# Deformable layers: the first offsets from four pixel rows, chunk 1 convolved from the stack, first reads issued by ScalarE, first hats in three pieces

## The chip, the cores and the metric

The kernel runs on one core of a Trainium2 chip. The metric is device time in microseconds of one execution: the kernel before took 4140.04 us, the median of three runs (4137.9 to 4140.67).

## The reference

Four residual stages work on x of shape (4, 32, 64, 64): an attention, an aggregation, a dynamic convolution, and seven deformable layers. Each stage adds its result to x. The change touches the last stage alone. One deformable layer is:

```python
def _layer(x, ow, ob, dw, g, b):
    offset = _conv2d(x, ow, ob)              # 3x3 convolution, 32 -> 18 channels
    y = _deform_conv2d(x, offset, dw)        # bilinear samples at 9 moved taps, then 32 x 32 x 9
    mean = y.mean(axis=(0, 2, 3))
    var = y.var(axis=(0, 2, 3))
    yn = (y - mean[None, :, None, None]) * lax.rsqrt(var + EPS)[None, :, None, None]
    return jax.nn.relu(g[None, :, None, None] * yn + b[None, :, None, None])

out_1 = L(1, L(0, x)); out_2 = L(4, x); out_sum_1 = out_1 + out_2
out_1 = L(3, L(2, out_sum_1)); out_2 = L(5, out_sum_1); out_3 = L(6, out_sum_1)
return out_1 + out_2 + out_3
```

## The kernel before

All activations lie as 128 partitions (4 images x 32 channels) by 64 x 64 pixels, in two padded tiles (`d_pad`). The layers run one after another in the order 0, 4, 1, 2, 5, 6, 3; the program's names carry the layer (e1s_... belongs to layer 1). Each layer runs `window_sample` (L1316), then a branch for far offsets that this input does not enter, then the normalisation.

`window_sample` cuts the image into 16 rows of 16 tiles of 4 x 4 pixels. Around each tile lies a window of 10 x 12 pixels; the windows stand in a DRAM table (`windows_scratch`). Layers 0, 1, 2 and 3 are "fresh": their input is new, so they write that table first. Layers 4, 5 and 6 read the table that is there. Instead of gathering, the kernel makes for each pixel and tap a row of weights over the window: a hat function of the row offset times a hat function of the column offset. A matmul of window and weights then gives the samples.

The stages of a layer, and the engine of each:

- PE convolves the offsets (`convolve`, L1448), 512 pixels (a chunk, two tile rows) at a time: nine taps of 512 columns, each seen as two passes in the trace. Chunks 0 to 2 are convolved like this at the start. Chunks 3 to 7 come inside the sweeps, from `stack`, a copy of the input with the three horizontal taps stacked in partitions, which POOL loads by 12 DMAs a chunk.
- ScalarE adds the bias and puts the offsets into `y` (`keep_conv`, L1580).
- SP and POOL store them to DRAM and read them back turned, so that taps and pixels lie in partitions (`offa`). The ninth tap goes another way: VectorE spreads it (`spread_last_tap`), PE turns it (`turn_last_tap`), VectorE keeps it (`keep_last_tap`, `offb`). This is done for parts of the image, `PARTS`, given in tile rows.
- VectorE makes the hats of a tile row (`shift`, `make_hats`) and the products of row and column hats (`products_b` for the ninth tap, `products_a` for four tiles of the other eight).
- PE turns the products (`turn`), ScalarE copies them (`keep_weights`), PE selects (`select`), ScalarE copies the samples (`keep_samples`), and PE multiplies by the layer's weights (`multiply`).

A sweep is one tile row; there are 17, since three taps of the last row reach one further. The order on each engine is written out by hand; PE runs two turns ahead of its selects. The engines meet by semaphores. A queue issues in order, so a DMA that waits holds up what is behind it on its issuing engine. The lines that matter on SP, in their order, are:

```python
store_offsets(0)
if fresh: ...                      # the table: three stores
load_offsets(0)
if fresh: sp.wait_ge(stored, 16 * 3)
for i in range(2): load_windows(i)
store_offsets(1)
load_offsets(1)
```

VectorE begins with `spread_last_tap(0)`, the table copies, `keep_last_tap(0)`, `shift(0)`, `make_hats(0)`, and then goes through the sweeps.

## Time and profile before

| | |
|---|---|
| median of three runs | 4140.04 us |
| the profiled execution | 4133.46 us, span 4131.7 us |
| PE busy | 3212.2 us (78%) |
| VectorE busy | 2924.6 us (71%) |
| ScalarE busy | 1834.3 us (44%) |
| POOL busy | 301.5 us (7%) |
| mean granted clock of TensorE | 0.887 |

The shares are means over four stages. The deformable layers fill the span from about 1298 us to its end, some 400 us each. In the rows further down, PE is TensorE's matmuls, PEld its weight loads, DVE is VectorE, ACT ScalarE, SPq and POOL the engines that issue DMAs. In brackets behind an instruction stands the idle time of its engine ahead of it, and what ended that.

### The profile page before, as it was taken

Reading aid. Unit: us, or ns where it says so; the run is one execution under the profiler, and the core shown is the slowest. Engines: PE = TensorE matmul, PEld = TensorE weight load, DVE = VectorE, ACT = ScalarE, POOL = GpSimd, SP = SyncE. Lnnn points to the kernel's source line nnn. Section 1 sums busy time; section 2 is a strip of 40 time slices with the busy share of each in tenths; the row PEclk is TensorE's granted clock in tenths of the full one; section 3 lists DMA queues with packets and bytes.
Section 4 is the critical chain, followed back from the end, with each engine's and each line's share of the span. In section 5 each row is a group of like instructions: output and inputs, shape, how many; then the busy total and the mean of one; then the engine's idle time right before and its main releaser. Section 6 shows DMA issues by size and latency. Waiting matters only on the chain. (4 is left out here: it accounts for less than half of the span.)

```text
span 4131.7 us, 87431 instructions
## 1 busy us (share of the span) xinstructions
PE 3212.2 (78%) x37273; PEld 2362.4 (57%) x37273; DVE 2924.6 (71%) x3681; ACT 1834.3 (44%) x2892; POOL 301.5 (7%) x513
## 2 busy tenths in 40 slices
PE   1478885402555999799979997999799879988997
PEld 1255553001233777477757774777477747766775
DVE  5888885667785778377747774777568657865785
ACT  1244454001001556355635663556356535654564
POOL 0000000000102200120011001100210021002100
PEclk6688887756777999899989998999899989999998
DMA  4000001035002321242123213321331133114311
GB/s 121 1 2 2 2 2 44 5 78 119 6 0 69 78 69 56 41 94 58 49 70 85 66 41 80 79 63 40 65 88 54 36 77 82 52 33 100 80 51 49
DMA packets 149391, 225.98 MB, mean 55 GB/s; under 512 B 118656, under 2 KB 123476, under 8 KB 132530
## 3 DMA queue, kind: packets, MB, share of 16 engines
q1 hardware_dynamic: 133746, 183.74, 17.6%
q0 software_dynamic: 15232, 36.29, 4.0%
q8 instruction: 313, 5.13, 0.5%
q14 instruction: 100, 0.82, 0.1%
HBM read 157.63 MB, written 24.83 MB: 44 GB/s over the span
## 5 line engine op out<-in xcount | busy, mean ns | idle before, releaser
L514 PE MATMUL a_lg_ps<-a_rmat,a_strings 96*128 96x512 f32 x256 | 160.7, 777 | 79.7 <-DVE top_x L593 46.4
L1703 DVE TENSOR_TENSOR e4s_wta<-e4s_hats 128x640 f32<-128x640 f32 x204 | 154.7, 818 | 34.6 <-PE e4s_turn_ps L1501 34.6
L1703 DVE TENSOR_TENSOR e0s_wta<-e0s_hats 128x640 f32<-128x640 f32 x204 | 154.7, 818 | 34.4 <-PE e0s_turn_ps L1501 34.4
L1703 DVE TENSOR_TENSOR e5s_wta<-e5s_hats 128x640 f32<-128x640 f32 x204 | 154.7, 819 | 34.4 <-PE e5s_turn_ps L1501 34.4
L1703 DVE TENSOR_TENSOR e2s_wta<-e2s_hats 128x640 f32<-128x640 f32 x204 | 154.7, 819 | 34.3 <-PE e2s_turn_ps L1501 34.3
L1703 DVE TENSOR_TENSOR e1s_wta<-e1s_hats 128x640 f32<-128x640 f32 x204 | 154.7, 818 | 34.4 <-PE e1s_turn_ps L1501 34.4
L1703 DVE TENSOR_TENSOR e3s_wta<-e3s_hats 128x640 f32<-128x640 f32 x204 | 154.7, 819 | 34.3 <-PE e3s_turn_ps L1501 34.3
L1703 DVE TENSOR_TENSOR e6s_wta<-e6s_hats 128x640 f32<-128x640 f32 x204 | 154.7, 819 | 34.3 <-PE e6s_turn_ps L1501 34.3
L1599 ACT COPY e1s_wsel<-e1s_turn_ps 120x1024 f32<-120x1024 f32 x136 | 135.7, 1018 | 56.9 <-PE e1s_turn_ps L1501 56.9
L1599 ACT COPY e2s_wsel<-e2s_turn_ps 120x1024 f32<-120x1024 f32 x136 | 135.7, 1018 | 56.6 <-PE e2s_turn_ps L1501 56.6
L1599 ACT COPY e0s_wsel<-e0s_turn_ps 120x1024 f32<-120x1024 f32 x136 | 135.7, 1018 | 56.2 <-PE e0s_turn_ps L1501 56.1
L1599 ACT COPY e4s_wsel<-e4s_turn_ps 120x1024 f32<-120x1024 f32 x136 | 135.6, 1018 | 55.8 <-PE e4s_turn_ps L1501 55.7
L1599 ACT COPY e6s_wsel<-e6s_turn_ps 120x1024 f32<-120x1024 f32 x136 | 135.7, 1019 | 55.7 <-PE e6s_turn_ps L1501 55.7
L1599 ACT COPY e5s_wsel<-e5s_turn_ps 120x1024 f32<-120x1024 f32 x136 | 135.6, 1019 | 55.5 <-PE e5s_turn_ps L1501 55.5
L1599 ACT COPY e3s_wsel<-e3s_turn_ps 120x1024 f32<-120x1024 f32 x136 | 135.6, 1018 | 55.1 <-PE e3s_turn_ps L1501 55.1
L469 ACT COPY a_pt<-a_turn_ps 128x512 f32<-128x512 f32 x128 | 69.1, 587 | 198.8 <-PE a_turn_ps L525 198.8
L514 PEld LDWEIGHTS a_lg_ps<-a_rmat,a_strings 96*128 96x128 f32 x256 | 56.1, 239 | 173.2 <-DVE top_x L593 80.5
L1501 PE MATMUL e2s_turn_ps<-d_ident,e2s_wta 128*120 128x128 f32 x1088 | 145.0, 283 | 3.4 <-DVE e2s_wta L1703 3.4
L1501 PE MATMUL e1s_turn_ps<-d_ident,e1s_wta 128*120 128x128 f32 x1088 | 144.9, 283 | 3.4 <-DVE e1s_wta L1703 3.4
L1501 PE MATMUL e0s_turn_ps<-d_ident,e0s_wta 128*120 128x128 f32 x1088 | 143.9, 281 | 3.2 <-DVE e0s_wta L1703 3.2
L1501 PE MATMUL e4s_turn_ps<-d_ident,e4s_wta 128*120 128x128 f32 x1088 | 144.0, 282 | 2.6 <-DVE e4s_wta L1703 2.6
L1501 PE MATMUL e5s_turn_ps<-d_ident,e5s_wta 128*120 128x128 f32 x1088 | 142.9, 280 | 3.9 <-DVE e5s_wta L1703 3.9
(662 smaller groups left out, 7953.0 us busy)
## 6 DMA issues: line engine op xcount, KB each, us to landing
b_wb<-pixel_weights_scratch SPq DMA_DIRECT2D x36, 512.0 KB
e0s_win<-windows_scratch SPq DMA_DIRECT2D x51, 320.0 KB
e4s_win<-windows_scratch SPq DMA_DIRECT2D x51, 320.0 KB
...
```

What stands on the lines that cost most here:

```text
L469: act.copy(pt[:, 4 * k:4 * k + 4, :], turn_ps[:, k % 2, :].rearrange("p (m n) -> p m n", n=P)).then_inc(turned_copied, 1)
L514: pe.matmul(lg_ps[:, e % 2, :], strings[0:96, e * P:(e + 1) * P], rmat[0:96, e * CH:(e + 1) * CH], start=True, stop=True).then_inc(lg_read ...
L1501: step = pe.transpose(turn_ps[0:WIN, k % 2, j, n * P:(n + 1) * P], wta[:, quad % 2, (2 * ((u - 1) % 2) + j) * B + n, :], ident[:, :])
L1599: act.copy(view(wsel[0:WIN, h % 2, 2 * (u - 1), 0, :], 0, [[COLS, 2 * B], [1, P]]), turn_ps[0:WIN, k % 2, :, :].rearrange("p a (n f) -> p ...
L1703: step = dve.tensor_tensor(view(to, a * 40, [[WIN, m], [Q, WR], [1, Q]]), view(hat, 0, [[HATS, m], [1, WR], [0, Q]]), view(hat, WR + Q * a ...
```

## The change

Part 0 of the offsets becomes one tile row instead of two; the parts are now rows 0, 1 to 3, 4 to 9 and 10 to 15. Chunk 0 is convolved in two halves of four pixel rows into two different banks; in fresh layers the second half stands behind the table's transposes. Chunk 1 is convolved from `stack`, whose load POOL issues at the very start. The reads of part 0 that SP issued are now issued by ScalarE. The last tap of part 1 is turned before the sweeps, where it was turned in sweep 0. The hats of sweep 0 are made in three pieces: the ninth tap's, the first four tiles', the other twelve tiles'. The hats of sweep 1 are made behind the last products of sweep 0, where they stood between its second and third quad. The parts 2 and 3 are stored and read at sweeps 3 and 7 instead of 4 and 7.

```diff
-PARTS = ((0, 2), (2, 6), (6, 10), (10, 16))
+PARTS = ((0, 1), (1, 4), (4, 10), (10, 16))
...
+        stacks = (1, 3, 4, 5, 6, 7)
...
@@ SP
                 store_offsets(0)
...
-                load_offsets(0)
                 if fresh:
                     sp.wait_ge(stored, 16 * 3)
                 for i in range(2):
                     load_windows(i)
                 store_offsets(1)
-                load_offsets(1)
+                load_offsets(sp, 1)
                 for i in range(2, TILES_Y):
-                    if i in (4, 7):
-                        store_offsets((4, 7).index(i) + 2)
+                    if i in (3, 7):
+                        store_offsets((3, 7).index(i) + 2)
...
@@ POOL
                 pool.memset(offb[:, :, :, :], 0.0).then_inc(cleared, 1)
+                load_stack(1)
...
+                for c in stacks[1:]:
+                    pool.wait_ge(conv, 2 if c == 3 else c)
+                    load_stack(c)
@@ PE
-                    if c >= 3:
-                        pe.wait_ge(stacked, 16 * 3 * B * (c - 2))
+                    if c in stacks:
+                        pe.wait_ge(stacked, 16 * 3 * B * (stacks.index(c) + 1))
...
-                convolve(0, range(TAPS))
+                def convolve_rows(half, sem):
+                    for tap in range(TAPS):
+                        first = half * Q + tap // 3
+                        step = pe.matmul((y_ps, sel_ps)[half][:, 0, half * ROWPX:(half + 1) * ROWPX], ow[:, tap, :],
+                                         src[:, first:first + Q, tap % 3:tap % 3 + W], start=(tap == 0), stop=(tap == TAPS - 1))
+                    step.then_inc(sem, 1)
+
+                convolve_rows(0, conv_begun)
+                if not fresh:
+                    convolve_rows(1, conv)
                 if fresh:
...
                 turn_last_tap(0)
+                if fresh:
+                    convolve_rows(1, conv)
                 for c in range(1, 3):
                     convolve(c, range(TAPS))
+                turn_last_tap(1)
...
-                    if (h, u) in ((1, 1), (5, 1), (13, 1)):
-                        turn_last_tap(1 + (1, 5, 13).index(h))
+                    if (h, u) in ((5, 1), (13, 1)):
+                        turn_last_tap(2 + (5, 13).index(h))
@@ ScalarE
-                keep_conv(0)
+                keep_conv(0, (0,))
                 if fresh:
                     for g in range(0, SCOLS, 2):
                         keep_table(act, act.copy, g)
+                else:
+                    keep_conv(0, (1,))
+                load_offsets(act, 0)
+                if fresh:
+                    keep_conv(0, (1,))
@@ VectorE
                 keep_last_tap(0)
-                shift(0)
-                make_hats(0)
+                shift(0, TILES_X)
+                make_hats(0, TILES_X)
+                products_b(0)
+                shift(0, 0, 4)
+                make_hats(0, 0, 4)
+                products_a(0, 0)
+                spread_last_tap(1)
+                shift(0, 4, TILES_X)
+                make_hats(0, 4, TILES_X)
                 for i in range(TILES_Y):
-                    products_b(i)
-                    products_a(i, 0)
+                    if i:
+                        products_b(i)
+                        products_a(i, 0)
                     products_a(i, 1)
...
-                    if i + 1 < TILES_Y:
+                    if 0 < i < TILES_Y - 1:
                         shift(i + 1)
                         make_hats(i + 1)
...
                     if i in (0, 2, 6):
                         keep_last_tap((0, 2, 6).index(i) + 1)
+                    if i == 0:
+                        shift(1)
+                        make_hats(1)
```

How the order changes is shown at three places. The first is PE at the opening of layer 1, from its first matmul to its first select; before:

```order
L1465 MATMUL e1s_y_ps<-d_pad,d_ow 128x512 x9
L1550 MATMUL e1s_turn_ps<-d_ident,d_pad 128x128 x33
L1481 MATMUL e1s_y_ps<-d_ident,e1s_last 64x8 x8
L1465 MATMUL e1s_y_ps<-d_pad,d_ow 128x512 x18
L1496 MATMUL e1s_turn_ps<-d_ident,e1s_wtb 120x2x8x8 x4
L1501 MATMUL e1s_turn_ps<-d_ident,e1s_wta 120x128 x16
L1519 MATMUL e1s_sel_ps<-e1s_wsel,e1s_win 32x144 x8
```

and now:

```order
L1550 MATMUL e1s_y_ps<-d_pad,d_ow 128x256 x9
L1563 MATMUL e1s_turn_ps<-d_ident,d_pad 128x128 x33
L1485 MATMUL e1s_y_ps<-d_ident,e1s_last 64x8 x4
L1550 MATMUL e1s_sel_ps<-d_pad,d_ow 128x256 x9
L1463 MATMUL e1s_y_ps<-e1s_stack,d_tall 32x512 x12
L1469 MATMUL e1s_y_ps<-d_pad,d_ow 128x512 x9
L1485 MATMUL e1s_y_ps<-d_ident,e1s_last 64x8 x12
L1500 MATMUL e1s_turn_ps<-d_ident,e1s_wtb 120x2x8x8 x4
L1505 MATMUL e1s_turn_ps<-d_ident,e1s_wta 120x128 x16
L1523 MATMUL e1s_sel_ps<-e1s_wsel,e1s_win 32x144 x8
```

The second half of chunk 0 has moved behind the table's transposes, chunk 1 is twelve matmuls from the stack, and twelve matmuls of the last tap stand ahead of the first turn.

The second place is VectorE in layer 1, from the first shift on (hats are the hat functions, wtb and wta the products, far the reductions of the largest offset); before:

```order
L1683 TENSOR_TENSOR e1s_hats<-e1s_offa,d_hatk 128x64x10
L1687 TENSOR_TENSOR e1s_hats<-e1s_offb,d_hatk 128x8x10
L1683 TENSOR_TENSOR e1s_hats<-e1s_offa,d_hatk 128x64x12
L1687 TENSOR_TENSOR e1s_hats<-e1s_offb,d_hatk 128x8x12
L1694 SCALAR_TENSOR_TENSOR e1s_hats<-e1s_hats 128x1584
L1695 TENSOR_SCALAR e1s_hats<-e1s_hats 128x1584
L1703 TENSOR_TENSOR e1s_wtb<-e1s_hats 128x8x40 x3
L1703 TENSOR_TENSOR e1s_wta<-e1s_hats 128x16x40 x6
```

and now, from the products of the ninth tap on (its hats stand ahead of them):

```order
L1738 TENSOR_TENSOR e1s_wtb<-e1s_hats 128x8x40 x3
L1717 TENSOR_TENSOR e1s_hats<-e1s_offa,d_hatk 128x16x10
L1717 TENSOR_TENSOR e1s_hats<-e1s_offa,d_hatk 128x16x12
L1729 SCALAR_TENSOR_TENSOR e1s_hats<-e1s_hats 128x352
L1730 TENSOR_SCALAR e1s_hats<-e1s_hats 128x352
L1738 TENSOR_TENSOR e1s_wta<-e1s_hats 128x16x40 x3
L1675 COPY e1s_last<-e_y 128x384 x2
L1717 TENSOR_TENSOR e1s_hats<-e1s_offa,d_hatk 128x48x10
L1717 TENSOR_TENSOR e1s_hats<-e1s_offa,d_hatk 128x48x12
L1729 SCALAR_TENSOR_TENSOR e1s_hats<-e1s_hats 128x1056
L1730 TENSOR_SCALAR e1s_hats<-e1s_hats 128x1056
L1738 TENSOR_TENSOR e1s_wta<-e1s_hats 128x16x40 x3
```

Ahead of the first quad of products stand the hats of four tiles instead of sixteen, and the spread of the last tap of part 1 has come between the first and the second quad.

The third place is SP at the opening of layer 4, which has no table to write (win are the windows, offa the offsets read back); before:

```order
L1369 DMA offsets_scratch<-e_y 288x1x32 x2
L1388 DMA e4s_offa<-offsets_scratch 48x8x32
L1383 DMA e4s_offa<-offsets_scratch 4x8x32
L1383 DMA e4s_offa<-offsets_scratch 12x8x32
L1383 DMA e4s_offa<-offsets_scratch 4x8x32
L1383 DMA e4s_offa<-offsets_scratch 12x8x32
L1361 DMA e4s_win<-windows_scratch 40x2048 x6
L1369 DMA offsets_scratch<-e_y 288x1x64 x4
```

and now:

```order
L1392 DMA offsets_scratch<-e_y 288x1x16 x2
L1384 DMA e4s_win<-windows_scratch 40x2048 x6
L1392 DMA offsets_scratch<-e_y 288x1x48 x4
L1373 DMA e4s_offa<-offsets_scratch 48x8x48
L1368 DMA e4s_offa<-offsets_scratch 4x8x48
```

The five reads of part 0 have left SP, so the six window loads follow its two stores at once; the reads that follow now belong to part 1. In layer 1 the order is the same, with the three table stores between the first stores and the windows.

## Rows read from the trace of the kernel before

**Rows 1.** Stretches of e1, e4: length; busy PE, PEld, DVE, ACT, POOL; clock, DMA, GB/s.
```profile
2102.60:2142.60 40.00, 34.97 (x127) 19.76 (x130) 15.64 (x28) 7.50 (x13) 11.03 (x21) 0.88 0.51 142
2142.60:2165.30 22.70, 20.32 (x257) 15.08 (x257) 17.98 (x32) 11.94 (x19) 2.39 (x5) 0.91 0.13 22
...
2185.90:2207.40 21.50, 20.39 (x262) 16.80 (x262) 12.27 (x21) 12.86 (x22) 4.23 (x8) 1.00 0.49 113
...
2273.00:2296.60 23.60, 22.78 (x280) 18.84 (x281) 14.53 (x24) 13.13 (x22) 0.00 (x0) 0.93 0.35 91
2296.60:2315.70 19.10, 18.48 (x232) 15.09 (x233) 15.56 (x22) 11.96 (x20) 0.00 (x0) 1.00 0.18 54
...
1699.40:1741.40 42.00, 30.92 (x94) 15.47 (x98) 13.06 (x25) 5.08 (x8) 11.00 (x21) 0.83 0.44 85
1741.40:1762.80 21.40, 19.65 (x257) 14.18 (x257) 17.96 (x32) 11.94 (x19) 2.39 (x5) 0.94 0.12 22
```

**Rows 2.** Order of time in e1: start, us, engine, line, operation, tiles, count [idle].
```profile
2130.49 0.82 DVE L1683 TENSOR_TENSOR e1s_hats<-e1s_offa,d_hatk 128x640 f32<-128x640 f32 x1 [12.86 <-DMA e1s_offa<-offsets_scratch]
2131.23 0.23 DVE L1687 TENSOR_TENSOR e1s_hats<-e1s_offb,d_hatk 128x80 f32<-128x80 f32 x1
...
2132.54 1.81 DVE L1694 SCALAR_TENSOR_TENSOR e1s_hats<-e1s_hats 128x1584 f32<-128x1584 f32 x1
...
2134.38 0.98 DVE L1695 TENSOR_SCALAR e1s_hats<-e1s_hats 128x1584 f32<-128x1584 f32 x1
2135.40 1.29 DVE L1703 TENSOR_TENSOR e1s_wtb<-e1s_hats 128x320 f32<-128x320 f32 x3
2136.61 4.49 DVE L1703 TENSOR_TENSOR e1s_wta<-e1s_hats 128x640 f32<-128x640 f32 x6
2136.84 1.08 PE L1496 MATMUL e1s_turn_ps<-d_ident,e1s_wtb 128*120 128x128 f32 x4 [3.79 <-DVE e1s_wtb L1703]
...
2146.65 1.16 DVE L1650 COPY e1s_last<-e_y 128x512 f32<-128x512 f32 x2
```

**Rows 3.** VectorE's wait in e4; issues by line with us to landing, e1, e4.
```profile
1729.28 0.83 DVE L1683 TENSOR_TENSOR e4s_hats<-e4s_offa,d_hatk 128x640 f32<-128x640 f32 x1 [17.32 <-DMA e4s_offa<-offsets_scratch]
...
e1s_offa<-offsets_scratch POOLq DMA_DIRECT2D x4, 8.0 KB, 3.4
...
e4s_offa<-offsets_scratch POOLq DMA_DIRECT2D x4, 8.0 KB, 6.9
```

**Rows 4.** Order of time, the opening of e1.
```profile
2102.59 9.45 PE L1465 MATMUL e1s_y_ps<-d_pad,d_ow 128*128 128x512 f32 x18 [8.55 <-PEq L70]
...
2112.07 1.20 ACT L1587 ACTIVATE e_y<-e1s_y_ps,d_ob 128x256 f32<-128x256 f32 x2 [12.16 <-PE e1s_y_ps L1465]
...
2113.30 1.74 SPq L1369 DMA_DIRECT2D offsets_scratch<-e_y  x2
...
2117.28 2.66 SPq L1402 DMA_DIRECT2D windows_scratch<-e1s_wsel  x3
2117.33 15.72 PE L1465 MATMUL e1s_y_ps<-d_pad,d_ow 128*128 128x512 f32 x36
2117.75 3.40 POOL L1436 DMA_DIRECT2D e1s_offa<-offsets_scratch  x6 [2.73 <-DMA offsets_scratch<-e_y]
...
2121.14 5.91 POOL L1443 DMA_DIRECT2D e1s_stack<-d_pad  x12
...
2126.04 2.58 SPq L1361 DMA_DIRECT2D e1s_win<-windows_scratch  x6
```

**Rows 5.** Order of time in e1: turns of the last tap, and chunk 3 from the stack.
```profile
2155.20 1.82 PE L1481 MATMUL e1s_y_ps<-d_ident,e1s_last 128*64 128x8 f32 x32
...
2159.81 2.78 PE L1459 MATMUL e1s_y_ps<-e1s_stack,d_tall 96*32 96x512 f32 x24
```

**Rows 6.** Order of time in e1: SP's stores and ten of eleven reads of part 1.
```profile
2134.29 3.81 SPq L1369 DMA_DIRECT2D offsets_scratch<-e_y  x4
...
2143.92 4.24 SPq L1383 DMA_DIRECT2D e1s_offa<-offsets_scratch  x10
```

More of the change, by code:

```diff
@@ L1335, in window_sample @@
         part_of = [k for k, (i0, i1) in enumerate(PARTS) for _ in range(i0, i1)]
-        chunk_part = [part_of[2 * c] for c in range(NCH)]
+        stacks = (1, 3, 4, 5, 6, 7)
         def chunk_bank(c):
@@ L1354, in keep_table, with load_offsets, load @@
             copy(staging[:, 0:n, g, :], tab_banks[g % 4][:, 0:n * P].rearrange("p (b f) -> p b f", b=n)).then_inc(tab_copied[g % 2], 1)
+        def load_offsets(eng, k):
+            s0, s1 = sweeps(k)
+            if k == 0:
+                eng.wait_ge(stored_there, 16 * (B // 2))
+            eng.wait_ge(off_stored[k], 16 * (B if k else B // 2))
+            cols = (s1 - s0) * TILES_X
+            def load(p0, m, tap, rho, shift):
+                at = offsets[0, 0, tap, rho:rho + m, :]
+                source = bass.AP(at.tensor, at.offset + (1 + s0 - shift) * TILES_X,
+                                 [[(TILES_Y + 1) * TILES_X, m], [TAPS * PER_TILE * (TILES_Y + 1) * TILES_X, 2 * B], [1, cols]])
+                eng.dma_start(offa[p0:p0 + m, :, s0 * TILES_X:s1 * TILES_X], source).then_inc(off_loaded[k], 16)
+            at = offsets[0, 0, 0, 0:1, :]
+            source = bass.AP(at.tensor, at.offset + (1 + s0) * TILES_X,
+                             [[(TILES_Y + 1) * TILES_X, 3 * PER_TILE], [TAPS * PER_TILE * (TILES_Y + 1) * TILES_X, 2 * B], [1, cols]])
+            eng.dma_start(offa[0:3 * PER_TILE, :, s0 * TILES_X:s1 * TILES_X], source).then_inc(off_loaded[k], 16)
+            for tap in range(3, TAPS_A if k else 5):
+                ky = tap // 3
+                load(tap * PER_TILE, ky * Q, tap, (Q - ky) * Q, 1)
+                load(tap * PER_TILE + ky * Q, (Q - ky) * Q, tap, 0, 0)
         with nc.Block() as block:
@@ L1449, in convolve @@
                     if taps[0] == 0 and c:
-                        pe.wait_ge(conv_kept, 2 * (1 if c == 2 else c))
+                        pe.wait_ge(conv_kept, (1, 2)[c - 1] if c < 3 else 2 * c)
                         if c >= 2:
@@ L1579, in _, with keep_conv @@
             def _(act):
-                def keep_conv(c):
-                    act.wait_ge(conv, c + 1)
-                    k = chunk_part[c]
-                    i0, _ = PARTS[k]
-                    part, ni = region(k)
-                    for half in range(2):
+                def keep_conv(c, halves=range(2)):
+                    if c or halves[0]:
+                        act.wait_ge(conv, c + 1)
+                    else:
+                        act.wait_ge(conv_begun, 1)
+                    for half in halves:
+                        k = part_of[2 * c + half]
+                        i0, _ = PARTS[k]
+                        part, ni = region(k)
+                        bank = sel_ps[:, 0, :] if (c, half) == (0, 1) else y_ps[:, chunk_bank(c), :]
                         to = view(part, (2 * c + half - i0) * TILES_X, [[Q * ni * TILES_X, Q], [1, TILES_X], [ni * TILES_X, Q]])
-                        act.activation(to, y_ps[:, chunk_bank(c), half * ROWPX:(half + 1) * ROWPX].rearrange("p (r j c) -> p r j c", r=Q, c=Q),
+                        act.activation(to, bank[:, half * ROWPX:(half + 1) * ROWPX].rearrange("p (r j c) -> p r j c", r=Q, c=Q),
                                        ACT.Identity, bias=ob[:, layer:layer + 1]).then_inc(conv_kept, 1)
@@ L1660, in keep_last_tap, with shifted_by @@
                     dve.wait_ge(offb_kept, 2 * (k + 1))
+                shifts = [0]
+                def shifted_by(step):
+                    shifts[0] += 1
+                    step.then_inc(shifted, 1)
                 def look_far(k):
@@ L1708, in products_b @@
                 def products_b(i):
-                    dve.wait_ge(hatted, i + 1)
+                    dve.wait_ge(hatted, i + 3 if i else 1)
                     if i:
@@ L1715, in products_a @@
                     quad = 4 * i + q
+                    dve.wait_ge(hatted, i + 3 if quad else 2)
                     if quad >= 2:
```

85 lines of the change are left out of this document (35 added, 50 removed).

## The prediction

> **What bounds the kernel now.** I read the table of stretches first, one layer at a time, then the order of time of a layer's opening, then the landing times of its DMAs. The seven deformable layers (e0, e4, e1, e2, e5, e6, e3) run one program. Four of them (e0 to e3) also write the table of windows, three (e4 to e6) reuse it; e1 and e4 stand for the two kinds, with three more like e1 and two more like e4. A stretch "sweep n" runs from its first select matmul to that of sweep n+1. The reader is to see in [rows 1] three regimes. From sweep 7 on PE holds the pace: 18.48 of 19.10 us busy. In sweeps 0 to 6 PE carries extra work (22.70 us in sweep 0 of e1, 21.50 in sweep 2, 23.60 in sweep 6). The opening, from the first matmul T to the first select, is 40.0 us in e1 and 42.0 in e4, and there PE isn't the bound: in e1 the turns begin after 3.79 us of waiting for VectorE's products [rows 2], and VectorE itself stood 12.86 us in e1 and 17.32 in e4 until the offsets came back from DRAM [rows 2, 3]. So the opening is a chain: convolve, store, read back, hats, products, turn, select. What is gained there is kept, because everything after is PE work in order, unless a later wait takes it.
>
> **Prices.** T is 2102.59 in e1, 1699.4 in e4. A warm convolution pass of 512 columns is 15.72/36 = 0.44 us; the 18 of chunk 0 take 9.45 instead of 7.9, so 1.6 us go to the low clock at the start [rows 4]. VectorE: a shift costs (0.82-0.23)/560 = 1.05 ns an element and 0.15 fixed, the two hat operations 1.81/1584 = 1.14 ns and 0.98/1584 = 0.62 ns; all shifts and hats of a sweep take 4.9 (2130.49 to 2135.40), products_b 1.2, a quad of products_a 4.49/2 = 2.25 [rows 2].
>
> **The four table layers.** *PE.* Half the columns: 3.9 + 1.6 = 5.5, so the first row's offsets are convolved at T+5.5, not T+9.45 (ends: half of 9.45 is 4.7, all at the low clock 7.9). The table then takes what it took, 2112.05 to SP's store at 2117.28, 5.2 [rows 4]: T+10.7. Second half of chunk 0, 3.9: T+14.7. Chunk 1 from the stack costs what chunk 3 costs, 2.78 [rows 5] instead of 7.9: T+17.5. Its stack loads are 12 POOL issues, 5.91 us [rows 4], and sit in time that POOL only waited; they are over at T+6.3, so POOL's two stores wait for nothing. Chunk 2, 7.9: T+25.4. The last tap of part 1, moved here from sweep 0, is three rows instead of four, 3/4 of 1.82 [rows 5]: T+26.8. From the first turn to the first select it took 5.8 (2136.84 to 2142.60), of which 2.25 was products that will be there already: 3.5. First select at T+30.3, against T+40.0.
>
> *VectorE.* ScalarE's copy is half of 1.20, so the first store issues at T+6.2; before, POOL read back 4.45 after the first store (2113.30 to 2117.75): T+10.7, and its six issues end at T+14.1. Landing took 3.4 with the table store moving [rows 3]; before, the reads on SP stood behind that store, and VectorE was released 13.2 after it was issued (2117.28 to 2130.49). Floor T+17.5, ceiling T+23.9; I take t0 = T+20, nearer the row of POOL's reads beside the same table store. The quarter: 0.3 + 0.35 + 0.45 + 0.25 = 1.35, one quad 2.25, the spread of the next last tap 3/4 of 1.16 [rows 2]: t0+4.5 = T+24.5, ahead of PE, so PE decides the first select. Its end for this layer is T+23.9+4.5+1.4+3.5 = T+33.3.
>
> On the moved reads the row shows that POOL's small reads landed in 3.4 beside the table store but in 6.9 beside the window loads of e4 [rows 3]: a queue of one's own helps, and large transfers still hold it up. By the Trainium skill ("DMA: Bandwidth & Descriptors", Queues, rings and completion order) SP and ACT each own one ring on each of the same 16 engines, and an engine goes round its rings packet by packet; by that ACT's reads slip between the windows and t0 is at the floor, which in the three layers below is worth 2.5 us each (13.5 instead of 11) and gives 4075. The Trainium skill's "Trainium Kernel Development and Optimization" (Key Constraints) speaks against the move: issuing from several engines only saves issue time; by that t0 is at the ceiling, 4.9 us worse in each of the three, and gives 4097. The two rows, 3.4 and 6.9, agree with the first in part and with the second in part.
>
> *The wait that takes its place.* Part 0 now ends after row 0, so the hats of sweep 1 need part 1. VectorE gets there at t0 + 4.5 + 3.3 (three quarters of hats) + 2.25 + 0.65 (the reductions: 2141.10 to 2146.65 less 4.9) + 4.5 + 0.5 = t0+15.7 = T+35.7. SP issues the windows 8.76 after the table store (2126.04-2117.28): T+19.5, then part 1's stores behind them, then its reads [rows 4, 6]. Before, those reads began to issue at 2143.5 (2143.92 less one issue of 0.42), 17.5 after the windows and 9.3 after the stores (2134.29). With the stores now 2.6 behind the windows: floor T+19.5+2.6+9.3 = T+31.4, ceiling T+37.0; one queue carries both, so the stores' bytes follow the windows' and I take T+36.5. Eleven reads issue in 11 x 0.42 = 4.6 [rows 6]; they land and wake in 2.5, with little else moving (from 1 to 6.9, the slow landing in [rows 3]): T+43.6, between T+37 and T+48.5. VectorE stands 7.9 us. Then hats 4.9, products 1.2 + 2.25, turn and copy 2.5: sweep 1 begins at T+54.5. PE alone would have begun it at T+30.3 + 19.5 = T+49.8 (19.5: 22.70 less the 1.82 that left, less most of its idle time [rows 1]). Before it was T+62.7 (2165.3): 8.2 earlier.
>
> *Given back.* Sweep 2 turns six rows of last tap instead of four: at least half of 1.82, at most the difference between sweep 6, which has six, and sweep 2: 23.60-21.50 = 2.1 [rows 1]; 1.5. Quads of sweep 1 that come late: 0.5. Net 8.2 - 2.0 = 6.2 a layer, 25 for four; ends 1 (reads at T+48.5) and 11 (no stall, PE's T+49.8).
>
> **The three others.** Both halves of chunk 0 run on at once, T+9.5. SP issues the windows right behind its two stores (1.74), T+7.9, ahead of the reads. The reads issue at T+10.7 and meet the windows. Floor T+17.5 as above; ceiling: in e1 VectorE was released 17.2 after the first store (2113.30 to 2130.49) and e4's landing is 3.5 slower, T+26.9 at most; I take T+22, the middle: both rows of landings bear on it, the fast one by the separate queue, the slow one by the windows. PE waits for the stack of chunk 1 until T+9.7 to T+13.2 (issues to T+6.3, landing 3.4 to 6.9), and ends chunk 2 by T+24 at the latest. So VectorE decides: spread at T+26.5, last tap 1.4, 3.5 to the first select, T+31.4; sweep 1 at T+50.9 against T+63.4 (1762.8). Part 1's reads are no wait here, since windows and stores started 11 us earlier than in e1. 12.5 less 1.5 for sweep 2: 11 a layer, 33 for three; ends 6.1 (t0 at T+26.9) and 13.5 (t0 at T+17.5, where PE's T+24 decides).
>
> The other edits cost nothing that shows: five issues on ScalarE, 1.7 at SP's prices, stand where it waits for chunk 0's second half or chunk 1; six smaller VectorE instructions more are in the sums; the later parts' stores and reads (one sweep earlier for part 2) have a sweep to land. If that cover went, part 2's reads would stall sweep 3 as part 1's do sweep 1.
>
> **Sum.** 25 + 33 = 58: 4133.46 - 58 = 4075.5 for the profiled execution; the median of the runs is 6.6 above it, so 4082. Own range by the ends, 4 x 1 + 3 x 6.1 = 22 and 4 x 11 + 3 x 13.5 = 85: 4055 to 4118.
>
> **Rivals.**
> 1. No stall at part 1: stores and reads pass the windows. For: T+31.4 is possible by the old interval. Against: one queue. 4 x 11 + 33 = 77: 4063.
> 2. Only PE's work counts: the waits just move and what stays is chunk 1 on the stack, 7.9 - 2.8 = 5.1, less 1.5, times seven: 25, 4115. For: PE is the bound in every sweep. Against: the opening's idle time.
> 3. Slower: the window loads, now ahead of offsets in SP's order, starve them. It decides if part 1's hats start after T+50 in the table layers (before: no such wait) and t0 falls after T+33 in the others. If draining takes half as long again, T+45.8 for the reads, hats at T+52.9 (3 late), and t0 = T+6.2 + 1.5 x 20.7 = T+37.3 (4 late), sweep 2's cost included: 4 x 3 + 3 x 4 = 24, 4164. Against: before, windows and stack together had drained by then.
> 4. No change: gains and the stalls of sweeps 1 and 2 cancel.
>
> **Chances.** Forecast 0.59, rival 1 0.16, rival 2 0.15, rival 3 0.06, none 0.04. A measurement tells 0.2% (8 us) from nothing: faster 0.90, same 0.04, slower 0.06. For 8 in 10 the range takes in the ends of the sum, rival 1, and rival 2 to a little past its value: 4054 to 4118.
>
> **What would show it.** First select near T+30 in both kinds; VectorE waiting for the offsets until T+20 and T+22; in table layers a second wait of some 8 us for the offset reads before sweep 1's shifts, none in the others; chunk 1 as 24 passes in 2.8; sweep 2 near 23; sweeps 7 on still 19.1. Wrong it would be if that second wait is absent or above 15 us, if the stack of chunk 1 or SP's windows hold PE, or if ScalarE's issues delay chunk 0's second row.

## The result, and the profile after

The changed kernel takes 4113.8 us, the median of four runs (4110.24 to 4118.55), beside 4138.97 for the kernel before on the same chip: a ratio of 0.9941, 95% interval 0.9924 to 0.9958. It is faster by 25 us where 58 were forecast. The profiled execution took 4114.24 us (span 4112.4), 19.2 less than the one of before.

The place of the missing gain is read from the length of each layer, from its first convolution matmul to that of the next (the last to the end of the span). First the stretches of the kernel before, layers 0, 4, 1, 2, 5, 6, 3 in this order. Columns: stretch, length, then busy time and instructions of PE, PEld, DVE, ACT and POOL, granted clock, DMA share, GB/s.

```profile
1298.20:1699.40 401.20, 366.16 (x4219) 282.36 (x4219) 277.46 (x419) 217.95 (x345) 37.03 (x70) 0.96 0.26 68
1699.40:2102.60 403.20, 361.63 (x4186) 278.18 (x4186) 274.87 (x415) 215.65 (x340) 36.85 (x70) 0.96 0.26 62
2102.60:2508.70 406.10, 366.32 (x4219) 283.40 (x4219) 281.88 (x420) 218.08 (x345) 36.87 (x70) 0.96 0.26 67
2508.70:2911.30 402.60, 366.45 (x4218) 283.44 (x4218) 277.47 (x419) 218.14 (x345) 36.84 (x69) 0.96 0.27 67
2911.30:3316.40 405.10, 361.90 (x4185) 277.80 (x4186) 279.24 (x416) 215.60 (x340) 36.86 (x70) 0.96 0.26 62
3316.40:3720.50 404.10, 359.49 (x4185) 276.44 (x4186) 279.21 (x416) 215.39 (x340) 36.83 (x70) 0.96 0.26 62
3720.50:4131.70 411.20, 364.45 (x4218) 281.42 (x4218) 281.86 (x420) 217.94 (x345) 36.86 (x69) 0.96 0.27 70
```

The same stretches of the changed kernel:

```profile
1298.90:1697.60 398.70, 360.63 (x4242) 281.70 (x4242) 278.76 (x425) 218.09 (x345) 43.91 (x81) 0.96 0.27 71
1697.60:2098.60 401.00, 358.17 (x4209) 280.84 (x4209) 276.25 (x421) 215.91 (x340) 42.89 (x81) 0.95 0.26 65
2098.60:2498.60 400.00, 359.73 (x4242) 281.11 (x4242) 283.19 (x426) 218.13 (x345) 43.91 (x82) 0.96 0.27 70
2498.60:2897.90 399.30, 362.06 (x4242) 282.63 (x4243) 278.99 (x425) 218.45 (x345) 43.54 (x82) 0.96 0.27 70
2897.90:3301.10 403.20, 356.46 (x4209) 279.93 (x4210) 280.70 (x422) 215.54 (x340) 42.84 (x82) 0.95 0.26 65
3301.10:3704.00 402.90, 356.23 (x4209) 279.80 (x4209) 280.76 (x422) 215.50 (x340) 42.84 (x81) 0.95 0.26 65
3704.00:4112.40 408.40, 361.74 (x4242) 282.49 (x4242) 283.43 (x426) 218.42 (x345) 43.58 (x81) 0.95 0.27 73
```

The four table layers (rows 1, 3, 4 and 7) gain 2.5, 6.1, 3.3 and 2.8, together 14.7 where 25 were forecast. The three that reuse the table (rows 2, 5, 6) gain 2.2, 1.9 and 1.2, together 5.3 where 33 were forecast. So the larger miss is in the reuse layers.

Stretches of e1 and e4 in the changed kernel, cut at the first selects as in [rows 1]: opening, sweep 0 and sweep 2 of each.

```profile
2098.60:2128.10 29.50, 29.22 (x167) 20.26 (x171) 15.19 (x31) 8.01 (x14) 17.20 (x33) 0.92 0.66 183
2128.10:2157.00 28.90, 20.00 (x224) 12.44 (x224) 21.35 (x37) 11.54 (x19) 2.53 (x6) 0.82 0.25 56
...
2177.60:2200.20 22.60, 21.34 (x282) 17.82 (x283) 13.03 (x21) 12.99 (x22) 4.78 (x8) 1.00 0.51 134
...
1697.60:1739.30 41.70, 27.95 (x132) 18.91 (x133) 13.52 (x31) 5.45 (x9) 16.93 (x33) 0.76 0.52 110
1739.30:1757.90 18.60, 16.83 (x224) 11.68 (x225) 17.30 (x30) 11.61 (x19) 2.39 (x5) 1.00 0.07 14
...
1778.50:1802.10 23.60, 22.75 (x280) 18.62 (x282) 14.00 (x23) 13.14 (x22) 4.74 (x8) 0.93 0.50 124
```

In e1 the opening fell from 40.0 to 29.5, PE is busy for nearly all of it, and sweep 0 grew from 22.7 to 28.9: a wait there took 6 of the 10 us back. In e4 the opening is 41.7, as long as it was. Sweep 2 gives back 1.1 in e1 and 2.1 in e4 (21.5 in both before).

The opening of e1, in order of time (start, us, engine, line, operation, tiles, count, idle time and its end). T is 2098.6.

```profile
2118.37 0.59 DVE L1717 TENSOR_TENSOR e1s_hats<-e1s_offa,d_hatk 128x160 f32<-128x160 f32 x2 [6.00 <-DMA e1s_offa<-offsets_scratch]
2118.67 2.79 SPq L1384 DMA_DIRECT2D e1s_win<-windows_scratch  x6
...
2121.50 8.24 SPq L1392 DMA_DIRECT2D offsets_scratch<-e_y  x4
...
2141.49 0.82 DVE L1717 TENSOR_TENSOR e1s_hats<-e1s_offa,d_hatk 128x640 f32<-128x640 f32 x1 [7.20 <-DMA e1s_offa<-offsets_scratch]
...
2147.76 1.11 PE L1500 MATMUL e1s_turn_ps<-d_ident,e1s_wtb 128*120 128x128 f32 x4 [8.38 <-DVE e1s_wtb L1738]
2148.80 5.35 PE L1463 MATMUL e1s_y_ps<-e1s_stack,d_tall 96*32 96x512 f32 x24
```

VectorE has part 0's offsets at T+19.8. SP puts six window loads ahead of part 1's stores, takes 8.24 to issue these (3.81 in [rows 6]), and VectorE stands 7.20 for part 1. PE then stands 8.38 at the turn of sweep 1, and chunk 3, which stands between that turn and sweep 1's first select, takes 5.35 where it took 2.78 [rows 5]. The granted clock of that stretch, and of the one in e4 in which the same 24 passes take 2.78:

```profile
2147.70:2154.00 6.30, 6.24 (x32) 1.98 (x36) 6.30 (x13) 0.59 (x1) 0.00 (x0) 0.50 0.01 3
...
1751.80:1755.00 3.20, 3.17 (x28) 1.22 (x32) 3.20 (x5) 0.59 (x1) 0.00 (x0) 1.00 0.03 8
```

Behind the 8.38 us of standing the granted clock is at its lower level (0.50, 1.2 GHz); in e4, where PE had stood 1.22 ahead of the same turn, it is at the upper one (1.00, 2.4 GHz).

The opening of e4, in order of time (T = 1697.65). Below it stand the landing time of POOL's four equal reads and the packets of ScalarE's queue (q10), both of the stretch from 1697.6 to 1729.6; then, from issue to landing, the last two of POOL's six reads (issued at 1711.8 and 1712.3), and what ScalarE's queue still moved from 1722.9 to 1728.6:

```profile
1707.38 2.70 SPq L1384 DMA_DIRECT2D e4s_win<-windows_scratch  x6
...
1709.45 3.45 POOL L1445 DMA_DIRECT2D e4s_offa<-offsets_scratch  x6 [2.21 <-DMA offsets_scratch<-e_y]
...
1709.60 1.71 ACTq L1368 DMA_DIRECT2D e4s_offa<-offsets_scratch  x4
...
1712.89 5.91 POOL L1426 DMA_DIRECT2D e4s_stack<-d_pad  x12
1713.01 10.34 SPq L1392 DMA_DIRECT2D offsets_scratch<-e_y  x4
...
1728.65 0.59 DVE L1717 TENSOR_TENSOR e4s_hats<-e4s_offa,d_hatk 128x160 f32<-128x160 f32 x2 [16.77 <-DMA e4s_offa<-offsets_scratch]
...
e4s_offa<-offsets_scratch POOLq DMA_DIRECT2D x4, 4.0 KB, 9.3
...
q10 hardware_dynamic: 688, 0.04, 2.1%
...
DMA to landing us min/median/max: 9.8/10.1/10.5
...
q10 hardware_dynamic: 343, 0.02, 4.6%
```

ScalarE's last issue ends at 1711.31, T+13.7, and VectorE is released at T+31.0. It waits 16.77, as long as before (17.32 in [rows 3]). What it waits for has changed, though. POOL's six reads are all in by 1722.8, T+25.2; half of the packets of ScalarE's queue (343 of 688) move only after that, and the last of them ends at 1727.4. The 688 packets are 0.04 MB in all, so their own bytes don't explain it. Beside them six window loads of 320 KB, issued from 2 us ahead of them on, and the stack of chunk 3 are under way.

In the kernel before, SP's five reads were not what e4 waited for. POOL's last two reads there, issued at 1716.9 and 1717.5, from issue to landing:

```profile
DMA to landing us min/median/max: 9.6/10.6/11.7
```

The sixth read took 11.7 and landed at 1729.19, and VectorE started at 1729.28; SP's reads had moved their last packet at 1717.3. The 6.9 in [rows 3] is the median of the four equal reads. So in e4 the change took five reads away from a queue on which they were early, and put them on one on which they came last.

### The profile page after: what moved, and what is told of

Its sections match the earlier page's. It is cut to its first block and busy times, and to the rows that moved or that the text cites. A ratio compares the mean times of both kernels' runs of the same rounds, so it can differ in the third digit from the quotient of the medians.

```text
span 4112.4 us, 88355 instructions
## 1 busy us (share of the span) xinstructions
PE 3176.7 (77%) x37441; PEld 2364.4 (57%) x37441; DVE 2934.6 (71%) x3723; ACT 1835.4 (45%) x2892; POOL 346.8 (8%) x597
## 5 line engine op out<-in xcount | busy, mean ns | idle before, releaser
L1738 DVE TENSOR_TENSOR e2s_wta<-e2s_hats 128x640 f32<-128x640 f32 x204 | 155.0, 819 | 37.2 <-PE e2s_turn_ps L1505 37.1
L1619 ACT COPY e5s_wsel<-e5s_turn_ps 120x1024 f32<-120x1024 f32 x136 | 135.7, 1018 | 51.6 <-PE e5s_turn_ps L1505 51.4
L1028 PE MATMUL b_banks<-b_acc,b_w 128*128 128x512 f32 x32 | 17.9, 696 | 164.0 <-DVE b_acc L1002 164.0
L1505 PE MATMUL e6s_turn_ps<-d_ident,e6s_wta 128*120 128x128 f32 x1088 | 143.3, 281 | 0.4 <-DVE e6s_wta L1738 0.4
```

Of the source, the lines that this page charges most:

```text
L1028: pe.matmul(banks[:, k % 4, :], w1[:, hf, :], af[:, c * CH:(c + 1) * CH], start=True, stop=True).then_inc(h_mm, 1)
L1505: step = pe.transpose(turn_ps[0:WIN, k % 2, j, n * P:(n + 1) * P], wta[:, quad % 2, (2 * ((u - 1) % 2) + j) * B + n, :], ident[:, :])
L1619: act.copy(view(wsel[0:WIN, h % 2, 2 * (u - 1), 0, :], 0, [[COLS, 2 * B], [1, P]]), turn_ps[0:WIN, k % 2, :, :].rearrange("p a (n f) -> p ...
L1738: step = dve.tensor_tensor(view(to, a * 40, [[WIN, m], [Q, WR], [1, Q]]), view(hat, 0, [[HATS, m], [1, WR], [0, Q]]), view(hat, WR + Q * a ...
```

## The experiments

Each run is an edit of the changed kernel. In the expectations, "table layers" are e0 to e3, "reuse layers" e4 to e6, and T and t0 as in the prediction (t0: first hats of part 0's offsets). This table holds the smallest and the largest over the layers of each kind, the start of an instruction less T (T of each layer: its first convolution matmul).

| run | median, us | reuse: t0 | first select | sweep 1 | table: first select | hats of sweep 1 | sweep 1 |
|---|---|---|---|---|---|---|---|
| before | 4139 | 29.0–29.9 | 40.9–42.0 | 62.5–63.4 | 40.0–40.6 | 39.3–40.0 | 62.0–62.8 |
| changed | 4113.8 | 30.1–31.0 | 41.2–41.6 | 59.8–60.3 | 28.9–29.9 | 42.3–42.9 | 57.6–58.8 |
| r1 | 4099.4 | 15.6–15.8 | 25.1–25.7 | 54.9–55.5 | 29.4–30.9 | 42.7–44.1 | 56.8–59.3 |
| r2 | 4105.1 | 23.3–24.3 | 34.0–35.4 | 52.6–54.0 | 29.6–32.0 | 44.7–47.6 | 58.9–63.1 |
| r3 | 4120.1 | 15.7–17.1 | 27.2–28.4 | 58.1–59.5 | 29.7–32.0 | 44.9–48.0 | 58.9–63.3 |
| r4 | 4100.1 | 22.3–23.6 | 33.3–34.7 | 53.4–58.0 | 29.6–30.0 | 41.8–43.6 | 56.3–58.7 |
| p1 | 4098.2 | 29.9–31.1 | 40.8–42.2 | 58.2–60.0 | 29.1–29.8 | 41.9–44.7 | 53.4–56.3 |
| u1 | 4109.0 | 30.0–30.6 | 40.8–41.5 | 59.4–60.1 | 33.9–35.0 | 41.3–43.3 | 55.3–58.6 |
| b1 | 4059.2 | 19.0–19.5 | 28.8–30.2 | 47.4–49.3 | 29.4–30.2 | 37.5–38.3 | 51.5–53.5 |
| b2 | 4064.7 | 20.0–21.2 | 32.3–34.3 | 50.9–52.9 | 28.8–30.7 | 36.8–38.2 | 50.9–53.9 |
| c1 | 4041.8 | 19.6–20.3 | 30.0–30.7 | 47.3–48.5 | 29.1–31.1 | 37.4–38.9 | 48.1–49.6 |
| c2 | 4035.4 | 15.4–15.7 | 24.7–25.2 | 44.2–46.7 | 28.6–29.9 | 37.1–38.0 | 47.9–48.7 |
| c3 | 4074.4 | 19.5–20.1 | 34.7–35.4 | 52.0–52.7 | 32.6–34.9 | 38.9–41.4 | 49.9–52.4 |
| c4 | 4045.4 | 20.0–21.4 | 29.5–30.8 | 47.1–48.4 | 34.1–35.0 | 40.4–41.3 | 51.4–52.3 |
| c5 | 4055.1 | 22.8–25.0 | 33.9–36.0 | 51.3–53.7 | 28.7–30.3 | 36.3–38.3 | 47.2–49.1 |

**What holds part 0's reads: r1 (windows later), r2 (stack of chunk 3 later), r3 (both).**

```diff
                 if fresh:
                     sp.wait_ge(stored, 16 * 3)
+                else:                                    # r1, r3
+                    sp.wait_ge(off_loaded[0], 16 * 5)
+                    sp.wait_ge(loaded_there, 16 * 6)
                 for i in range(2):
                     load_windows(i)
...
                 for c in stacks[1:]:
+                    if c == 3:                           # r2, r3
+                        pool.wait_ge(off_loaded[0], 16 * 5)
+                        pool.wait_ge(loaded_there, 16 * 6)
                     pool.wait_ge(conv, 2 if c == 3 else c)
```

> In the layers that reuse the table (e4, e5, e6) SP waits for all reads of part 0 to land before it loads the windows; nothing else is changed against the changed kernel. Without the windows ahead they land by T+15 to T+17, VectorE begins part 0's hats at about T+17 instead of T+31, PE's chunk 2 (end T+22) decides, the first select comes at T+27 to T+29 instead of T+41.6, and 12 to 14 us are gained in each of three layers: 4114 - 40 = 4074. Rival S: the reads are slow of themselves (64-byte pieces, or stores that land late): VectorE still begins at T+31, the windows come later, and the time is 4114 or up to 4130. Rival K: the stack load alone holds the reads: VectorE begins at T+25 or later, under 6 us a layer, 4096 or more.

> POOL waits for all reads of part 0 to land before it loads the stack of chunk 3 (all layers); the windows stay ahead. Theory Q: the reads still wait for the windows, which now drain by themselves: VectorE begins at T+23 to T+25 instead of T+31 in e4 to e6, 6 us each, and 0 to 2 us in each of the four table layers, where windows and part 1's stores share less: 4092 to 4096. Rival K: the stack held them, VectorE begins at T+17, 4074. Rival S: no change, 4114.

> Both waits of the two runs before it. Theory Q: as the first run, with windows that land sooner: first select in e4 to e6 at T+26.5 to T+28, 14 us in each of three layers and 0 to 2 in each table layer: 4066 to 4072. Rival S: 4114 or more.

r1 took 4099.44 (ratio 0.9906, 0.9890 to 0.9923), r2 4105.13 (0.9926, 0.9908 to 0.9943), r3 4120.12 (0.9955, 0.9938 to 0.9971). In order of time and in landing, e4 of r1 (T = 1697.5):

```profile
1708.47 2.27 ACTq L1368 DMA_DIRECT2D e4s_offa<-offsets_scratch  x4
...
1713.28 0.59 DVE L1720 TENSOR_TENSOR e4s_hats<-e4s_offa,d_hatk 128x160 f32<-128x160 f32 x2 [2.50 <-DMA e4s_offa<-offsets_scratch]
...
1716.17 9.32 SPq L1392 DMA_DIRECT2D offsets_scratch<-e_y  x4
...
1737.43 0.82 DVE L1720 TENSOR_TENSOR e4s_hats<-e4s_offa,d_hatk 128x640 f32<-128x640 f32 x1 [8.04 <-DMA e4s_offa<-offsets_scratch]
...
e4s_offa<-offsets_scratch POOLq DMA_DIRECT2D x4, 4.0 KB, 2.0
```

With the windows held back POOL's reads land in 2.0 instead of 9.3 and VectorE waits 2.50 instead of 16.77: without the windows in front the reads are in 15 us earlier. Holding back the stack alone brings 6 to 7 (r2). But in r1 the 16 us gained at the first select are 5 at sweep 1, since VectorE now stands 8.04 for part 1 here too. All three times missed the expectation (4074, 4092 to 4096, 4066 to 4072), r3's by most: with both held back the first select is early, but the hats of sweep 1 come at T+43 to 44, later than with r1 alone, and the table layers' at T+45 to 48, as in r2. That the late transfers fell on part 1 is the likely reason; no run shows it by itself.

**The queue of part 0's reads: r4, SyncE issues them again, behind the table stores and ahead of the windows.**

```diff
-                load_offsets(act, 0)
...
+                load_offsets(sp, 0)
                 if fresh:
                     sp.wait_ge(stored, 16 * 3)
```

> Undoes one part: the five reads of part 0 are issued by SP again, ahead of the windows (in the table layers behind the table's stores). Theory Q: in e4 to e6 these five land before the windows start; POOL's six still meet the windows, so VectorE begins at T+22 to T+26 instead of T+31, 5 to 9 us in each of three; in the table layers the reads stand behind the table store again, VectorE begins at T+24 instead of T+20 and the first select comes 4 us later, but part 1's reads decide the start of sweep 1 there, so 0 to 1 us is lost in each: 4090 to 4100. Rival M: issuing by ScalarE is what the table layers gained, 4 us lost in each of them and nothing won in the others: 4125 to 4130.

4100.05 us (0.9899, 0.9880 to 0.9919): undoing this part gains 14. In the reuse layers t0 comes 7 to 8 us earlier than by ScalarE's queue. There VectorE now waits for POOL's sixth read, as the expectation had it: in e4 it lands 9.8 us after its issue, at T+23.45, and the hats start at T+23.47. In the table layers t0 comes 1 to 2 later, and the first select not 4 but under 1.

**Chunk 3: p1 convolves it ahead of the turn of sweep 1.**

```diff
+                    if (h, u) == (1, 3):
+                        convolve(3, range(TAPS))
                     if k + 2 < HALVES * UNITS:
                         turn(k + 2)
...
-                    if h in (1, 3, 7, 9, 11) and u == 3:
+                    if h in (3, 7, 9, 11) and u == 3:
```

> In sweep 0 PE convolves chunk 3 ahead of the turn of sweep 1's first products, where it stood behind it; nothing else is changed against the changed kernel. Theory C: in the four table layers PE stands 8.4 us at that turn (VectorE waits for part 1), its clock falls, and then chunk 3's passes take 5.35 us instead of 2.78 in front of the first select of sweep 1. Moved into the wait they cost nothing there: sweep 1 begins at T+54 to T+55 instead of T+57.6 to T+58.8, 3 to 4 us in each of four layers, nothing in the other three: 4114 - 14 = 4100. Rival: sweep 1 waits for VectorE's and ScalarE's work alone, and chunk 3's place is no matter: 4114.

4098.23 us (0.9911, 0.9891 to 0.9931), 15.6 below the changed kernel. In e1 of p1, in order of time:

```profile
2133.01 2.76 PE L1463 MATMUL e1s_y_ps<-e1s_stack,d_tall 96*32 96x512 f32 x24
...
2141.35 1.11 PE L1500 MATMUL e1s_turn_ps<-d_ident,e1s_wtb 128*120 128x128 f32 x4 [5.58 <-DVE e1s_wtb L1740]
2142.39 1.19 PE L1523 MATMUL e1s_sel_ps<-e1s_wsel,e1s_win 120*32 120x144 f32 x16
```

Chunk 3 fills time in which PE stood anyway, at 2.76, and the select follows the turn at once. VectorE's wait for part 1 is what it was (6.98 in e1, 7.20 in the changed kernel); only what stood behind it has moved.

**Chunk 1: u1 convolves it with nine taps again.**

```diff
-        stacks = (1, 3, 4, 5, 6, 7)
+        stacks = (3, 4, 5, 6, 7)
...
-                load_stack(1)
...
-                for c in stacks[1:]:
-                    pool.wait_ge(conv, 2 if c == 3 else c)
+                for c in stacks:
+                    if c > 3:
+                        pool.wait_ge(conv, c)
                     load_stack(c)
```

> Undoes one part: chunk 1 is convolved by nine taps again, without its stack load; the rest of the change stays. Theory Q: the end of the opening hangs on DMAs, not on PE: in the table layers chunk 2 ends 5 us later (T+30) and the first select comes at T+34, but sweep 1 still waits for part 1, whose stores wait for chunk 1 (T+23.6 instead of T+18.8), 0 to 3 us; in e4 to e6 nothing, 4114 to 4126. Rival PE: chunk 1's 5.1 us are the gain of the change: 7 x 5 = 35 lost, 4149.

4108.97 us (0.9935, 0.9916 to 0.9954), below the 4114 to 4126 expected. The table layers' first select is 5 us later, sweep 1 is not, and the reuse layers don't move by more than 1. The 5.1 us of PE's work, all of rival 2, are worth nothing in this kernel. (The stack of chunk 3 need not wait for chunk 1 here, so the run undoes that too.)

**Part 1 first: b1 loads the second window behind part 1's stores and reads; b2 also puts the first window, in reuse layers, ahead of everything.**

```diff
-                for i in range(2):
-                    load_windows(i)
+                load_windows(0)          # b2: in fresh layers alone, in the others ahead of store_offsets(0)
                 store_offsets(1)
                 load_offsets(sp, 1)
+                load_windows(1)
```

> SP loads the windows of sweep 0, then stores and reads part 1, then loads the windows of sweep 1; before the windows of both sweeps came first. Theory Q: in the table layers part 1's stores stand behind 1 MB instead of 2 MB, the reads land at about T+37 instead of T+42.8, sweep 1 begins at T+48 to T+52 instead of T+58; in e4 to e6 ScalarE's reads meet half as many window packets and end with the stack of chunk 3 instead, VectorE begins at T+24 to T+27 instead of T+31: 4 x 7 + 3 x 5 = 43, 4070. Rival: part 1 is held by the stack load of chunk 3 and not by the windows: sweep 1 begins at T+56 or later, 4100 or more. Rival: the windows of sweep 1 now come too late and PE waits for them: 4114 or more.

> As the run before, and in e4 to e6, whose table is there, SP loads the windows of sweep 0 as its first DMAs of the layer. Theory Q: they drain with chunk 1's stack by T+11, so the reads of part 0 meet no window packets, VectorE begins at T+16 to T+18 instead of T+31, and sweep 1 begins at T+45 to T+48 instead of T+60: 4 x 7 + 3 x 13 = 67, 4047. Rival: the windows hold chunk 1's stack (PE needs it at T+11) and the first stores: VectorE at T+22 or later, 4070 or more.

b1 took 4059.17 us (0.9810, 0.9790 to 0.9831), b2 4064.74 (0.9828, 0.9808 to 0.9849). In e1 of b1:

```profile
2107.86 4.93 SPq L1392 DMA_DIRECT2D offsets_scratch<-e_y  x4
...
2123.89 0.82 DVE L1717 TENSOR_TENSOR e1s_hats<-e1s_offa,d_hatk 128x640 f32<-128x640 f32 x1 [1.72 <-DMA e1s_offa<-offsets_scratch]
...
2130.15 1.11 PE L1500 MATMUL e1s_turn_ps<-d_ident,e1s_wtb 128*120 128x128 f32 x4 [2.90 <-DVE e1s_wtb L1738]
2131.18 5.23 PE L1463 MATMUL e1s_y_ps<-e1s_stack,d_tall 96*32 96x512 f32 x24
```

One call moved by two lines gains 55 us. Part 1's stores issue in 4.93, VectorE's second wait falls from 7.20 to 1.72, and with one window in front instead of two the reuse layers' reads come 11 us earlier. b2, expected at 4047, shows that earlier isn't better: with the window ahead of part 0's stores these are issued when they were but land later, and the reads that wait for them are issued 5 us later (in e4 T+15.5 instead of T+9.9).

**Both together, and what the parts of the change are then worth: c1 is b1 with p1, c2 is c1 with r1's wait ahead of the first window, c3, c4 and c5 are c1 with one part of the change undone (the hats of sweep 0 in one piece, chunk 1 with nine taps as in u1, part 0's reads issued by SyncE as in r4).**

```diff
...                                       # products_b and products_a wait for one set of hats
-                shift(0, TILES_X)
-                make_hats(0, TILES_X)
+                shift(0)                 # c3
+                make_hats(0)
                 products_b(0)
-                shift(0, 0, 4)
-                make_hats(0, 0, 4)
                 products_a(0, 0)
                 spread_last_tap(1)
-                shift(0, 4, TILES_X)
-                make_hats(0, 4, TILES_X)
```

> SyncE loads the first window, then writes and reads back the offsets of part 1, and loads the second window last; and chunk 3's convolution is issued ahead of the turn of sweep 1's positions. The two single edits left the table layers' sweep 1 at T+51.6 to 53.5 (the first) and T+53.4 to 56.4 (the second). Theory that they are two different waits on one chain (part 1's offsets, then chunk 3 behind the turn): they add in the table layers, sweep 1 at T+49 to 51, the reuse layers as with the first edit alone (sweep 1 at T+47.4 to 49.3), time 4045 to 4052. Rival, that with the offsets in time the turn no longer stands and chunk 3 loses nothing behind it: no change on the first edit alone, 4055 to 4062.

> As the run before, and in the layers that reuse a table SyncE also waits for the landing of part 0's reads before it loads the first window. Theory that the first window's 8 KB packets are what still holds ScalarE's reads there: t0 at T+15.7 instead of T+19, first select T+25.5 to 27 instead of T+29, sweep 1 some 2.5 to 3 us earlier in three layers, so 8 to 9 us less than the run before. Rival, that part 1's offsets are written and read behind that window and come later by as much: first select earlier, sweep 1 unmoved, time as the run before within 4 us.

> As the run with both reorderings, but the hats of the first sweep in one piece again. Theory that the pieces were hidden behind late reads and count once these are in time: first select about 3 us later in each of seven layers, 10 to 20 us slower than the run with both reorderings. Rival, that sweep 1's positions or the windows bound the opening: within 4 us of it.

> As the run with both reorderings, but chunk 1 with nine taps on the image in place of the stack. In the kernel as changed this was worth nothing (4109 beside 4114), since part 1's offsets or reads set the turn. Theory that it counts once these are in time: table layers' first select 5 us later, sweep 1 3 to 5 us later, 12 to 30 us slower than the run with both reorderings. Rival, that TensorE has room for it anyway: within 4 us of it.

> As the run with both reorderings (4041.8 us), but SyncE issues part 0's reads again, ahead of the first window. In the kernel as changed that undoing gained 14 us (4100.05 beside 4113.8), since ScalarE's queue of reads stood beside two windows and a stack. Theory that a queue of one's own is worth less than an earlier place in SyncE's queue in itself: t0 T+16 to T+20 in the reuse layers, their sweep 1 1 to 3 us earlier, 4030 to 4041. Rival, that only the second window beside it made that queue slow, and that with it out of the way ScalarE's issue is worth what the change meant: the reads issued by SyncE are behind the table stores in the table layers (first select 1 to 3 us later there) and push window 0 and part 1 back, 4044 to 4065.

c1 took 4041.8 us (0.9769, 0.9753 to 0.9785), c2 4035.41 (0.9757, 0.9740 to 0.9773), c3 4074.35 (0.9852, 0.9836 to 0.9869), c4 4045.36 (0.9780, 0.9764 to 0.9797), c5 4055.06 (0.9802, 0.9782 to 0.9822). In e1 of c1:

```profile
2118.89 2.76 PE L1463 MATMUL e1s_y_ps<-e1s_stack,d_tall 96*32 96x512 f32 x24
...
2122.03 0.65 PE L1500 MATMUL e1s_turn_ps<-d_ident,e1s_wtb 128*120 128x128 f32 x4 [0.38 <-DVE e1s_wtb L1740]
```

PE's wait of 8.38 at this turn is 0.38, and chunk 3 takes 2.76. The two edits add: 55 and 16 alone, 72 together. c2 is the fastest kernel of the study, 102 us below the one before that was run beside it (4137.2); its 6.4 on c1 were expected as 8 to 9. c3 lost 33 where 10 to 20 were expected: the whole sweep's hats ahead of the first quad cost 3.5 to 5.3 us at the first select of each layer; of the three parts undone in c1 it is the dearest. c4 lost 3.6, within the rival's bound: 2 to 4 us later in each table layer's sweep 1, nothing in the others. c5 lost 13.3, in the rival's range and by one of its reasons: the table layers, where it saw a loss too, lost nothing; in the reuse layers the window went back, and sweep 1 came 3 to 6 us later.

In c5, in order of time in e4 (T = 1689.9): the reads stand ahead of the window on SP's queue, and VectorE still waits 10.84. Below that stand, for the last two of POOL's six reads (issued at 1703.9 and 1704.5), who waited for them and how long they took to land. In the second fence, c1, the same wait is 6.32 (T = 1688.2):

```profile
1701.78 1.40 SPq L1368 DMA_DIRECT2D e4s_offa<-offsets_scratch  x4
1703.22 1.69 SPq L1384 DMA_DIRECT2D e4s_win<-windows_scratch  x3
...
1714.88 0.59 DVE L1719 TENSOR_TENSOR e4s_hats<-e4s_offa,d_hatk 128x160 f32<-128x160 f32 x2 [10.84 <-DMA e4s_offa<-offsets_scratch]
...
  DVE e4s_hats L1719: 10.8, 1
...
DMA to landing us min/median/max: 5.1/7.8/10.4
```

```profile
1699.85 1.69 ACTq L1368 DMA_DIRECT2D e4s_offa<-offsets_scratch  x4
...
1708.47 0.59 DVE L1719 TENSOR_TENSOR e4s_hats<-e4s_offa,d_hatk 128x160 f32<-128x160 f32 x2 [6.32 <-DMA e4s_offa<-offsets_scratch]
```

So it is not SP's reads that hold c5 back: their last packet ends at 1704.4, T+14.4. POOL's sixth read is issued behind the first window load (1703.22) and lands at 1714.86, T+24.9, and VectorE starts at 1714.88. In c1 too POOL's sixth is the last (5.8 us, T+20.3), while the last packet of ScalarE's queue ends at T+17.8. In the changed kernel it is the other way round: POOL's are in at T+25.2, and ScalarE's last packet ends at T+29.8.

Undoing this part therefore does two things. It takes the five reads out of the company of the windows, and it moves the windows back, since SP waits for part 0's stores to land before it issues the reads: the first window load of e4 is issued at T+13.3 in c5 and at T+9.5 in c1. With two windows in front ScalarE's reads were the last, and taking them away gains 14 us (r4). With one they were not, and POOL's last read now runs beside the whole of the later window and takes 10.4 instead of 5.8: 13 us lost (c5). This last step is read from the times; no run tests it by itself.

## Why the prediction was wrong

- **Reuse layers, t0 at T+22: the step that failed.** It came at T+30.1 to T+31.0, past the ceiling of T+26.9. The prediction priced the five reads that moved to ScalarE by the landings of POOL's reads [rows 3] and took the middle of a fast row and a slow one. POOL's reads did keep to the ceiling (T+24.7 to T+25.2, although the last took 10.5 and not the 6.9 of the row); ScalarE's did not, as their last packet ends at T+28.9 to T+29.8. No row of the kernel before had a price for reads on that queue behind two windows. And before the change, the wait of e4, e5 and e6 had ended with POOL's last read, not with SP's five, so moving these had nothing to shorten there. "The middle" of two landings was not a reading either: r1, c1 and the changed kernel show three values of t0, about T+15.7, T+20 and T+30.5, with none, one and two windows in front.
- **Reuse layers, what the queues did.** In e4 of the changed kernel ScalarE's packets run from 1711.4 to 1727.4 beside the windows' packets of 8 KB, from 1708.5 to 1723.1. By the Trainium skill ("DMA: Bandwidth & Descriptors", Queues, rings and completion order) an engine changes between rings packet by packet, from which the prediction drew the floor. The trace agrees that the two queues' packets run side by side; the floor didn't follow, as the last small packet came 16 us after the last issue. By "Trainium Kernel Development and Optimization" (Key Constraints) of the Trainium skill several issuers save issue time alone. Here the issuer also decided whether the reads stood ahead of the windows or beside them, and t0 moved by 7 to 8 us in one direction (r4) and by 3 to 5 in the other (c5).
- **"Part 1's reads are no wait here": true only because t0 was late.** In the changed kernel VectorE does not wait for them in e4. With t0 at T+15.8 it waits 8.04 (r1, where the windows are later too). An early t0 alone doesn't bring the 11 us a layer: r4 has it at T+22.3 to T+23.6, nearly as forecast, and sweep 1 at T+53.4 to T+58.0, not T+50.9 (there the windows are later too, by 2.6 in e4).
- **Table layers, sweep 1 at T+54.5: a term left out.** The first select (T+30.3; measured 28.9 to 29.9), t0 (T+20; 18.4 to 20.0), VectorE's second wait (7.9; 7.20 in e1) and its end (T+43.6; 42.3 to 42.9) came as forecast. From there to sweep 1's first select 10.9 were allowed, 2.5 of them for turn and copy, and 15.5 were measured (T+42.9 to T+58.4 in e1). Chunk 3 stands in that stretch and was left out; behind a PE that had stood 8.38 us it costs 5.35. p1 took it out and sweep 1 came at T+53.4 to T+56.3. (The prediction's sum for PE alone, T+49.8, had chunk 3 in its 22.70; the sum for VectorE's path had not.)
- **Sweep 2, +1.5:** 1.1 in e1 and 2.1 in e4; the latter is the upper end.
- **The rivals.** Rival 2 gave 4115, nearly the measured time, and that was luck: u1 refutes its mechanism, as without chunk 1 on the stack the kernel is no slower. Rival 3's mechanism, windows ahead of offsets, is what took the reuse layers' gain; its threshold for them, T+33, was not reached. Rival 1, no stall at part 1, is what b1 comes near by changing SP's order, and with it the forecast's gain is exceeded (80 us).

What stays open: what moving POOL's six reads would bring, which are the last to land in the reuse layers of every run but the changed kernel, r2, p1 and u1, and which no run moves; and what the stack of chunk 3 is worth once the second window is late, which was not tried.
